# Q turned by VectorE through DRAM instead of by TensorE, in a gated cross-attention block with routed experts

### What is the reference?

```python
def xattn(latents, context):                 # latents = layernorm(x)
    kv = concat([context, latents], axis=1)              # 128 rows per batch
    q, k, v = latents @ Wq, kv @ Wk, kv @ Wv             # split in heads of 128
    q, k = rms_norm(q, q_norm_w), rms_norm(k, k_norm_w)  # over the head
    probs = softmax(q @ k.T / sqrt(128))
    return (probs @ v) @ Wo

def ffn(h):                                  # h = layernorm(x)
    ratio = mean(|h[:, 19:]|) / (mean(|h[:, :19]|) + 1e-8)
    scores = softmax(concat([h, ratio]) @ gate_w + gate_b)   # 3 experts
    # two best experts; the experts are those of a batch's first row
    return sum_i top_val[..., i] * expert_i(h)   # act(h @ w1 + b1) @ w2 + b2

x = x + tanh(g_xattn) * xattn(layernorm(x), ctx)
x = x + tanh(g_ffn) * ffn(layernorm(x))
```

### Which lines change?

Q takes the way of P. VectorE scales Q inside its PSUM bank, turns it there in 32 by 32 blocks into `q_blocks`, the sync queue writes the blocks to DRAM and reads them back in block order into `qT`. The four transposes of TensorE and the copy of ScalarE are gone. `add_y` and `o_low` move to the head of VectorE's unit. The router's products move from the short units into units 1 to 3 of an iteration, on the raw row, copied to PSUM first; mean and scale are applied to the sums later. The last units are put in another order.

```diff
+            def put_q(turned, half):
+                sp.wait_ge(q_turn, turned)
+                sp.dma_start(q_dram[half], q_blocks).then_inc(q_out, 16)
+
+            def get_q(turned, half):
+                sp.wait_ge(q_out, turned * 16)
+                sp.wait_ge(s_done, turned)
+                for j in range(4):
+                    src = q_dram[half].rearrange("(i k) (j x) -> j k i x", i=4, j=4)
+                    sp.dma_start(qT[j * 32:(j + 1) * 32, :].rearrange("k (i x) -> k i x", i=4), src[j]).then_inc(q_in, 16)
+
             def unit_loads(it, s):
+                if since(it, s, 1):
+                    turned = it * UNITS + s if isinstance(it, int) else sp.snap(it * UNITS + s)
+                    get_q(turned, (s + 1) % 2)
...
                 if since(it, s, 2):
                     get_p(turned, s % 2)
+                put_q(it * UNITS + s + 1 if isinstance(it, int) else sp.snap(it * UNITS + (s + 1)), s % 2)
                 for where, j in coming[1:]:
                     load_piece(where, j)
...
-            def q_turned(m):
-                act_e.wait_ge(tq_done, m + 1)
-                nc.scalar.activation(qT[:, :, :, :], ps_tq[:, :].rearrange("p (g b s) -> p b g s", g=GRP, b=NB),
-                                     ACT.Copy).then_inc(qT_set, 1)
...
             def scale_q(i, s):
                 dve.wait_ge(q_pow, i + 1)
-                wait(dve, tq_done, i)
-                V.tensor_tensor(qhat[:, :, :], q_bank[s].rearrange("p (g d) -> p g d", g=GRP),
-                                ssq[:, 2, :].unsqueeze(2).to_broadcast([P, GRP, HD]), ALU.mult).then_inc(q_set, 1)
+                heads = q_bank[s].rearrange("p (g d) -> p g d", g=GRP)
+                V.tensor_tensor(heads, heads, ssq[:, 2, :].unsqueeze(2).to_broadcast([P, GRP, HD]), ALU.mult).then_inc(q_set, 1)
+
+            def turn_blocks(bank, dst):
+                return V.transpose(dst.rearrange("p (j r c) -> p j r c", j=4, r=4), bank.rearrange("p (r j k) -> p j r k", r=4, j=4))
+
+            def turn_q(i, s):
+                dve.wait_ge(q_set, i + 1)
+                turn_blocks(q_bank[s], q_blocks).then_inc(q_turn, 1)
...
+            def gate_dot(q, k, j, e, row, cell):
+                if e == 0:
+                    dve.wait_ge(gw_in, 16)
+                    dve.wait_ge(y_added, cell + (q * (UNITS * ITS) - CELLS + 1))
+                    if not j:
+                        dve.wait_ge(g_kept, k + 1)
+                if e or j:
+                    dve.wait_ge(g_dot, k * NE + e)
+                V.tensor_scalar(ps_tq[:, :], row, 1.0, None, ALU.mult).then_inc(g_copy, 1)
+                dve.wait_ge(g_copy, k * NE + (e + 1))
+                V.tensor_tensor_reduce(out=ps_tq[:, :], in0=ps_tq[:, :], in1=gw_sb[:, :, e], scale=1.0, scalar=0.0,
+                                       op0=ALU.mult, op1=ALU.add, accum_out=hgt[:, j, e:e + 1]).then_inc(g_dot, 1)
...
+            one_cell = {1: ((0, 0), (0, None)), 2: ((0, 1),), 3: ((0, 2),)}
+            two_cells = {1: ((0, 0), (0, 1), (0, None)), 2: ((0, 2), (1, 0), (1, None)), 3: ((1, 1), (1, 2))}
...
                     if since(it, s, 2):
                         row_max(i - 2)
+                    if since(it, s, 5):
...
+                            add_y(i - 5, q % 2 * CELLS + s - 5)
+                    if since(it, s, 4):
+                        o_low(i - 4)
...
                     scale_q(i, s)
+                    turn_q(i, s)
...
+                    gate_parts(it, q, s)
...
-                    if since(it, s, 3):
-                        o_low(i - 3)
...
-            def turn_q(m):
-                pe.wait_ge(q_set, m + 1)
-                wait(pe, qT_set, m)
-                for g in range(GRP):
-                    last = nc.tensor.transpose(ps_tq[:, g * P:(g + 1) * P], qhat[:, g, :], ident)
-                last.then_inc(tq_done, 1)
...
             def scores(m, s):
-                pe.wait_ge(qT_set, m + 1)
+                pe.wait_ge(q_in, 64 * (m + 1))
...
+                    elif 1 <= s <= CELLS:
+                        pe.wait_ge(q_turn, i)
+                    elif since(it, s, 2):
+                        pe.wait_ge(q_turn, i - 1)
                     project_q(i, s, par, first_chunk if start and s == 0 else None)
...
-            turn_q(N - 1)
             turn_h(0)
-            pe.wait_ge(w_lo_set, FIRST_LO + NIT * TURNS - 4)
+            pe.wait_ge(w_lo_set, FIRST_LO + NIT * TURNS)
             project_o(N - 4, 4)
+            pe.wait_ge(q_turn, N - 1)
+            up(0)
             weigh_v(N - 3, 5)
             scores(N - 1, 7)
-            pe.wait_ge(w_lo_set, FIRST_LO + NIT * TURNS)
-            up(0)
             project_o(N - 3, 5)
```

More of the change, by code:

```diff
@@ L40, with flamingo_block @@
     ROWS += _n
-def flamingo_block(nc, x, ctx_rows, g_xattn, g_ffn, wq, wk, wv, wo, qnw, knw, gate_w, gate_b, w1, b1, w2, b2, consts, x2_dram, p_dram, out):
+def flamingo_block(nc, x, ctx_rows, g_xattn, g_ffn, wq, wk, wv, wo, qnw, knw, gate_w, gate_b, w1, b1, w2, b2, consts, x2_dram, p_dram, q_dram, out):
     fp32, f32r, i32 = mybir.dt.float32, mybir.dt.float32r, mybir.dt.int32
@@ L88, in flamingo_block @@
         khat_all = part(2 * NB)
-        qhat_all = part(GRP)
-        qT = part(GRP).rearrange("p (b g s) -> p b g s", b=NB, g=GRP)
+        q_blocks = part(GRP)
+        qT = part(GRP)
         pT = part(GRP)
@@ L136, in flamingo_block @@
         hg = sb("hg", [P, n12, NE])
[L137 to L140, removed]
+        hgt = sb("hgt", [P, 2, NE])
+        gate_stat = sb("gate_stat", [P, 2, 6]), sb("gate_mom", [P, 5, 2]), sb("gate_mean", [P, 2]), sb("gate_vare", [P, 2]), sb("gate_minus", [P, 2])
+        gate_mean, gate_vare = gate_stat[2:4]
+        gate_rstd = sb("gate_rstd", [P, 2])
+        gate_shift = sb("gate_shift", [P, 2])
+        gw_sum = sb("gw_sum", [P, NE])
         gwl = sb("gwl", [P, NE])
@@ L355, in gated, with stats_unit, strength_unit @@
             if q in (1, 2):
-                return (("short", it - ITS, it - q * ITS),)
+                return ((it - ITS, it - q * ITS),)
             if q == QUARTERS - 1 and not isinstance(it, int):
-                return tuple((("long", "short")[j], it * 2 - (2 * GATED - 2 * CELLS) + j, it * 2 - 2 * GATED + j) for j in range(2))
+                return tuple((it * 2 - (2 * GATED - 2 * CELLS) + j, it * 2 - 2 * GATED + j) for j in range(2))
             return ()
+        def stats_unit(q):
+            return 1 if q < QUARTERS - 1 else 3
+        def strength_unit(j):
+            return CELLS + j
         N = NUNIT
@@ L532, in _ @@
                     sp.dma_start(x2_rows[:, 0:n12, D:ROW], stat[:, :, :]).then_inc(stat_out, 16)
-                if s == 5:
+                if s == CELLS:
                     sp.wait_ge(tab_set, 1)
                     sp.wait_ge(stat_out, 16)
-                    for t in range(3):
-                        load_tile(t)
+                if s >= CELLS:
+                    load_half((s - CELLS) // 2, s % 2)
+            get_q(N, 1)
+            put_p(N - 1, 0)
             for k in range(LATE):
                 if k == 1:
-                    put_p(N - 1, 0)
-                if k == 2:
                     get_p(N - 1, 0)
+                    load_tile(2)
+                if k == 3:
+                    put_p(N, 1)
                 if k == 4:
-                    put_p(N, 1)
-                if k == 6:
                     get_p(N, 1)
@@ L591, in ln_power, with gate_power, gate_keep @@
                 pow_(rstd[:, 0:1], vare[:, 0:1], 1).then_inc(ln_pow, 1)
[L593 to L597, removed]
+            def gate_power(c, n):
+                pool.wait_ge(g_eps, c + 1)
+                pow_(gate_rstd[:, 0:n], gate_vare[:, 0:n], n).then_inc(g_norm, 1)
+                pool.wait_ge(g_norm, c + 1)
+                nc.gpsimd.tensor_tensor(gate_shift[:, 0:n], gate_stat[4][:, 0:n], gate_rstd[:, 0:n], ALU.mult).then_inc(g_pow, 1)
+            def gate_keep(k, j):
                 pool.wait_ge(g_dot, k * NE + NE)
@@ L622, in iteration @@
                         pow_(ssk[:, 2, :], ssk[:, 1, :], 2 * NB).then_inc(k_pow, 1)
[L623 to L629, removed]
+                    cells = gated(it, q)
+                    if cells and s == stats_unit(q):
+                        gate_power(it - ITS, len(cells))
+                    for j, (k, _cell) in enumerate(cells):
+                        if s == strength_unit(j):
+                            gate_keep(k, j)
+            nc.gpsimd.memset(hgt[:, :, :], 0.0).then_inc(g_kept, 1)
             nc.gpsimd.memset(hg[:, :, :], 0.0).then_inc(pTlo_set, 1)
+            nc.gpsimd.memset(asum[:, :], 0.0).then_inc(s_done, 1)
             nc.gpsimd.memset(half[:, :], -0.5).then_inc(s_init, 1)
@@ L657, in q_part @@
                 act_e.wait_ge(q_done, i + 1)
-                wait(act_e, tq_done, i)
+                wait(act_e, q_out, 16 * i)
                 for g in range(GRP):
```

(151 more changed lines are left out.)

103 lines of the change are left out of this document (42 added, 61 removed).

### What did one profiled run look like?

The page is one execution under the profiler, slowest core; times in us unless marked ns, Lnnn a source line. Parts: engine busy times, 40 slices in busy tenths (PEclk is TensorE's granted clock), DMA queues, the critical chain, the costliest instruction groups (busy, mean ns, idle before and its releaser), DMA issues.

```text
span 1672.3 us, 29636 instructions
## 1 busy us (share of the span) xinstructions
PE 1615.2 (97%) x8396; PEld 1353.0 (81%) x8396; DVE 1076.1 (64%) x2203; ACT 946.7 (57%) x3543; POOL 685.0 (41%) x604
## 2 busy tenths in 40 slices
PE   6999999999999999999999999999999998899998
PEld 5778888888887878787888888888888887788886
DVE  5666666665656575656666666666666686797764
ACT  4655656565646565656555565656564756555443
POOL 4443535353636353544444453545463544400000
PEclk9999999999999999999999999999999999999999
DMA  4443434242524243434433333434252434411111
GB/s 140 145 146 104 136 95 138 87 146 85 166 88 150 88 130 91 137 114 133 132 114 105 114 112 101 125 112 147 84 166 83 156 98 133 164 45 45 43 45 29
DMA packets 167987, 187.12 MB, mean 112 GB/s; under 512 B 20704, under 2 KB 102880, under 8 KB 167904
## 3 DMA queue, kind: packets, MB, share of 16 engines
q1 hardware_dynamic: 166896, 185.53, 36.0%
q10 hardware_dynamic: 1008, 0.59, 0.1%
HBM read 143.52 MB, written 42.53 MB: 111 GB/s over the span
## 4 chain that ended last, share of the span: by engine, by line
issue 44%; POOL 25%; PE 19%; DVE 6%; ACT 2%; SPq 1%; DMA 1%; POOLq 1%; DVEq 0%; ACTq 0%
POOL w_lo L581 18%; POOL ssk L576 3%; POOL ssq L576 2%; PE ps_kv L1374 2%; PE ps_kv L1376 2%; PE ps_kv L1375 2%; PE ps_o L1374 1%; PE ps_q L1376 1%; PE ps_q L1374 1%; PE ps_o L1376 1%; PE ps_q L1375 1%; PE ps_o L1375 1%; ACT ps_tp L692 1%; PE ps_s L1374 1%; PE ps_s L1376 1%
## 5 line engine op out<-in xcount | busy, mean ns | idle before, releaser
L576 POOL TENSOR_TENSOR ssq<-ssq,half 128x4 f32<-128x4 f32 x128 | 167.3, 1307 | 597.7 <-DVE ssq L875 597.7
L581 POOL TENSOR_TENSOR w_lo<-raw,w_hi 128x512 fp32r<-128x512 f32 x316 | 402.2, 1296 | 2.5 <-ACT w_hi L650 2.5
L692 ACT ACTIVATE ps_tp<-ps_s,nmax 128x128 f32<-128x128 f32 x512 | 173.6, 339 | 224.8 <-DVE nmax L912 224.8
L1374 PE MATMUL ps_kv<-w_hi,kvt_hi 128*128 128x512 f32 x640 | 258.9, 404 | 2.3 <-DVE work L894 2.2
L1376 PE MATMUL ps_kv<-w_hi,kvt_lo 128*128 128x512 f32 x640 | 251.6, 393 | 0.0
L1375 PE MATMUL ps_kv<-w_lo,kvt_hi 128*128 128x512 f32 x640 | 250.2, 391 | 0.0
L1374 PE MATMUL ps_y<-w_hi,parts 128*128 128x512 f32 x512 | 205.4, 401 | 0.0
L1375 PE MATMUL ps_y<-w_lo,parts 128*128 128x512 f32 x512 | 203.5, 397 | 0.0
L1376 PE MATMUL ps_y<-w_hi,parts 128*128 128x512 f32 x512 | 201.4, 393 | 0.0
L650 ACT ACTIVATE w_hi<-raw 128x512 fp32r<-128x512 f32 x316 | 182.6, 664 | 0.6 <-DMA raw<-in_L_ffn_w 0.6
L683 ACT ACTIVATE work<-ps_kv 128x128 f32<-128x128 f32 x256 | 67.1, 276 | 186.6 <-PE ps_kv L1376 186.6
(11 more groups left out here) (334 smaller groups left out, 3657.9 us busy)
## 6 DMA issues: line engine op xcount, KB each, us to landing
raw<-in_L_xattn_Wq SPq DMA_DIRECT2D x128, 256.0 KB, 3.0
raw<-in_L_xattn_Wo SPq DMA_DIRECT2D x128, 256.0 KB, 2.7
p_scratch<-work SPq DMA_DIRECT2D x128, 256.0 KB, 2.0
work<-p_scratch SPq DMA_DIRECT2D x512, 64.0 KB, 1.9
raw<-in_L_xattn_Wk SPq DMA_DIRECT2D x30, 256.0 KB, 2.9
raw<-in_L_xattn_Wv SPq DMA_DIRECT2D x30, 256.0 KB, 2.8
raw<-in_L_ffn_w SPq DMA_DIRECT2D x24, 256.0 KB, 2.8
x_scratch<-y SPq DMA_DIRECT2D x4, 1024.0 KB, 5.5
```

What stands on the lines that cost most here:

```text
L576: pow_ = lambda out, a, n: nc.gpsimd.tensor_tensor(out, a, half[:, 0:n], ALU.pow)
L581: nc.gpsimd.tensor_tensor(piece_home(w_lo, it, j), raw_piece(it, j), as_fp32(piece_home(w_hi, it, j)), ALU.subtract).then_inc(w_lo_set, 1)
L692: last = nc.scalar.activation(prob[:, r, :], ps_s[:, r * HD:(r + 1) * HD], ACT.Exp, bias=nmax[:, r:r + 1], accum_out=rsum[:, r:r + 1])
L1374: mm(out, a_hi_, b_hi_, start=k == 0, stop=False)
```

### How long did it take before?

| what | value |
| --- | --- |
| median of 3 runs | 1675.22 us (1673.75 to 1675.86) |
| the profiled execution | 1674.22 us, span 1672.3 us |
| PE busy | 1615.2 us, 97% |
| PE weight loads busy | 1353.0 us, 81% |
| DVE (VectorE) busy | 1076.1 us, 64% |
| ACT (ScalarE) busy | 946.7 us, 57% |
| POOL (GpSimd) busy | 685.0 us, 41% |
| DMA | 187.12 MB, mean 112 GB/s; 36.0% of the 16 engines' span on the sync queue |

### Faster or slower?

Change in run time: +0.48%.

The changed kernel takes 1683.07 us (median of 6 runs, 1680.74 to 1688.55) against 1675.58 us of the kernel before: 1.0048 times as long, 95% interval 1.003 to 1.0066. It is slower by 7.5 us where 63 us less was forecast.

What follows compares the result with a forecast made beforehand. TensorE, busy for 97% of the span, was taken to bound the kernel wherever the change acts. The terms summed as 1675.2 - 45 - 20 + 3 = 1613 us; the prediction was 1612 us, range 1597 to 1638 us.

Steps and rivals of the forecast that it cites:

- The transposes of Q in TensorE's stream: TensorE, every unit: removing Q's four transposes saves 0.35 us in each of 128 units, 45 us, all on the path.
- The V product's wait for the low part of P: TensorE's largest wait left, 30.6 us in 46 places; moving router products and ScalarE's copy of Q saves 20 us.
- VectorE can hold one more 0.72 us transposition per short unit: VectorE: Q's block transpose, about 0.72 us per unit, replaces the router product in short units; long units have room.
- The trip is hidden, at no cost: Q's DRAM trip, 2.0 us out and 1.9 back, should be hidden: Q is wanted some 7 us later.
- The way to the slower side: In-order sync queue waits for Q; scores or weights 0.6 us late in 128 units cost 77 us, about 1687 us.
- Router products in the long units and the new order of the last units: Router products of two operations and the last units' new order may cost about 3 us.

### Why was the prediction wrong?

**Main cause.** The changed kernel is slower because Q's trip through DRAM costs about 75 us, more than the 67 us that all the rest of the change saves. With the trip and its waits taken out and everything else kept, the kernel took 1608.5 us against 1683.1 us with it and 1675.6 us before the change. The trip's price falls on the three last, short units of each iteration: 8.58 us each with it, 7.16 us without, which over 42 units (14 iterations) is 60 of the 75 us. At most some 5 us of that are TensorE's clock: in three of these iterations the granted clock fell to 1.2 GHz when TensorE had just stood idle for Q for 2.0 to 2.5 us, and their short units took 27.1 us together against 25.4 us in the others. Without the trip it did not fall there.

**What the trip's price is made of.** With the same issues and waits, but transfers of 16 KB instead of 256 KB, the kernel took 1633.7 us. So 25 us come with the trip's issues and waits at that size, and 49 us with the full size of its transfers. For the first part: the sync queue issues its DMAs in order, at 0.43 us each, and a round of Q's read, P's write, P's read and Q's write has two landings that the next issue waits for; at 16 KB that round is 7.85 us where TensorE needs 7.16. For the second: at full size the same round is 8.90 us, its issues unchanged and its two landings longer by 0.62 and 0.48 us, in units in which the DMA engines are at a mean share of 0.71, against 0.59 with the small transfers and 0.55 before the change. P's own write did not grow, and yet it landed later, behind Q's read. In the short units of the changed kernel the queue waited 76.9 us for these landings and 3.2 us for engines; before the change it had waited 107.8 us there for P to be turned.

**Step by step.**

- The transposes of Q in TensorE's stream, 45 us on the path: right, and mis-sized. In the iterations without router products the last two of the four long units (units 2 and 3) fell from 13.98 and 13.94 to 13.5 us, 0.45 us each where 0.35 us was forecast; over 128 units that is some 58 us.
- The V product's wait for the low part of P, 20 of 30.6 us saved: right as a mechanism. Without the trip 4.2 us were left, 26 us saved. Not the 0.27 us of the short units that the prediction read, some 7 us in all, was the larger part: the first of the four last units waited 1.18 us in each of the eight iterations with router products, 9.4 us in all, and fell from 9.5 to 7.6 us. A row of such a unit in the kernel before:

```profile
1036.71 0.39 PE L1374 MATMUL ps_o<-parts,v_hi 128*128 128x256 f32 x1 [1.18 <-DVE parts L885]
```

With the trip 21.8 us were left, because the late write of Q held back ScalarE's squares and, behind them, P's high part: with the squares written elsewhere in the short units, 4.2 us were left with the trip too.
- VectorE can hold one more 0.72 us transposition per short unit: right. Without the trip it did all of it and the units ran at 7.16 us.
- **The trip is hidden, at no cost, since 3.9 us out and back fit into the 7 us until Q is wanted: this step failed.** The trip cost 75 us. The step added two landings and left out the queue that issues them. Q's blocks, turned at 1047.42 us, were sent at 1049.35 us, behind a wait for P's write and four issues of P's read, and the read back was issued at 1051.66 us: 4.2 us, more than the whole trip was to take, had gone before the way back began (4.2 us is also the mean of the short units). The durations were read from a kernel in which the queue had 745 us of waiting for P to spare, and from medians of all units; in the short units three loads of weights, P and Q share one round.
- The way to the slower side was named: the queue works in order, and scores and weights 0.6 us late in all 128 units would cost 77 us and give 1687 us. The mechanism was right for a part of the loss, and it was left outside the range. That its total came so near is luck: the lateness was 1.42 us in each of the short units and some 0.1 us at most in the others, and two thirds of it went with the size of the transfers, of which the prediction says nothing. What delays Q is a closed round of the queue that could be added up beforehand: four issues of 0.43 us twice, and two landings of about 2.0 us, some 7.5 us, against the 7 us that the prediction itself gave a short unit.
- Router products in the long units and the new order of the last units, 3 us: mis-sized. In iterations with products, units 2 and 3 take 14.35 instead of 13.52 us in the same kernel, 0.83 us in each of 16 units, 13 us; TensorE's transposes of the next cell wait there for the products (9.7 us are recorded as wait). The end is 4.6 us longer, with the trip and without it; why was not isolated. Together that is 18 us, not 3. The 13 us more from the transposes and the 6 us more from the V product's wait made up for it: 1675.6 - 58 - 26 + 13 + 5 = 1610 us, and the kernel without the trip took 1608.5 us. So the sum of the prediction, 1613 us, is nearly right without the trip, but by errors that cancel.

**Theories that fell.** ScalarE's waits for the single buffer of Q's blocks look like the cause, 69.9 us in 53 places; with the squares written elsewhere in the short units the kernel still took 1677.6 us, and the scores waited 47.2 instead of 28.8 us. Nor is it the queue's order alone. Q's write issued by ScalarE's queue gave 1655.9 us, but with P's write moved there as well it was 1679.6 us, with 3.60 us instead of 2.88 from P's write to its read; and Q's write issued ahead of P's read on the same queue gave 1675.3 us, with its landing at 3.1 instead of 2.3 us. In these two the shorter row was paid for with longer landings. The Trainium skill says in "DMA: Bandwidth & Descriptors", section "Issuing engines are not separate DMA queues", that DMAs started by different engines run on the same 16 DMA engines and interleave. The runs fit this: P's write, moved to ScalarE's queue, landed in 2.7 us by the median, against 2.1 us from the sync queue, and Q's in 2.1 to 2.3 us from either.

**Open.** How the 49 us divide between Q's own longer landings and the time by which Q's transfers hold back P's and the weights was not separated, nor whether bytes or pieces count. Traffic that nobody waits for, two copies of 256 KB per unit from DRAM to DRAM, made the kernel without the trip take 1749.5 us, with P's write landing in 5.9 us; those copies are not the trip's transfers, and their number is no measure of it. Why both writes on ScalarE's queue are 24 us worse than Q's alone is not shown. P's write was not issued late there, 0.11 us after P was turned; it landed later, and the granted clock fell eight times instead of twice, each time at a wait for Q of 1.8 to 3.1 us. The clock stood at 1.2 GHz for 30.7 us instead of 6.8 us, so by an estimate from these two numbers at most 12 of the 24 us are the clock's.

### What carries over to other kernels?

Work taken off the busiest engine and given to a DMA trip is only free if the queue that issues it has room: add up its issues and every landing it waits for in the shortest stage, and compare that round with the stage's time. In the profile the queue's own waits for its producers in that stage are its slack: 107.8 us in the short units before the change, none after. Moving an issue to another queue lightens the round, but the transfers still share the load: moving one write here gave 27 us back, moving two 3.5 us, and a new order on the same queue 8 us. Take landing times from the stage in which the trip will run, with its load, and expect transfers in front to lengthen the landing of a transfer that somebody waits for.

### What was not expected of the hardware?

- A DMA issue costs the sync queue 0.43 us back to back, 1.75 us for the four reads of 64 KB and 1.72 us for four of 4 KB.
- By the median a read of 64 KB landed in 2.1 us and one of 4 KB in 1.8 us: 16 times fewer bytes saved 0.3 us. But a write of 256 KB, which landed in 2.0 us before the change, took 2.7 us (P's, with both writes on ScalarE's queue), 3.1 us (Q's, issued ahead of P's read) and 5.9 us (P's, behind a copy from DRAM to DRAM), at mean DMA shares in the short units of 0.71, 0.73 and 0.58. The share alone does not tell the landing.
- A wait of some 2 us can cost more than itself: three waits of TensorE for Q of 2.0 to 2.5 us each came with a fall of the granted clock from 2.4 to 1.2 GHz.
